# Sixteen DMA engines, eight neighbouring rows each: another division of every input load

## Chip, cores and metric

The kernel runs on all 8 cores of one Trainium2 chip, every core with its own inputs and outputs and no exchange between cores. The metric is device time in microseconds of the slowest core. Each core computes with TensorE (matmuls into PSUM) and VectorE (multiplies out of PSUM into SBUF); transfers between DRAM and SBUF run on 16 DMA engines of the core, issued by SP (loads) and ScalarE's queue (the small table, and the stores).

## Reference

For 30 fields of 128 features and a batch of 512, every pair of fields has its own 128 x 128 matrix. The result of a pair is the projection of the first field times the second field, element by element:

```python
pairs = np.array(list(combinations(range(F), 2)))      # 435 pairs, F = 30
v_i = feature_emb[:, idx_i]                            # (512, 435, 128)
v_j = feature_emb[:, idx_j]
proj = jnp.einsum('bpd,ped->bpe', v_i, W)              # W: (435, 128, 128), float32
return proj * v_j
```

## The kernel before

Everything is float32. The 435 pairs are divided over 8 cores: 54 whole pairs each (a *step*) and one pair of which a core does half the batch. On a core 13 fields (*slots*) are held in SBUF, each as 128 features on the partitions by 512 batch columns; a step's matrix is another 128 columns. The tensor `inputs` has 13,696 columns on 128 partitions, and holds all of it in the order in which it is needed.

It comes in eight loads, issued by SP one after another with no wait between them. `LOADS` says which slots and how many steps' matrices a load brings: ((0,), 1), ((1, 2), 2), ((3,), 3), ((4,), 3), ((5, 6), 9), ((7, 8), 11), ((9, 10), 13), ((11, 12), 12). So the steps before which a new load must have landed are 0, 1, 3, 6, 9, 18, 29 and 42. In DRAM each load is a block of its own, laid out by the host: 128 rows, row p for partition p, rows one behind the other.

TensorE first runs six matmuls over zeros (L175), waits for the table of column numbers, and then takes the 54 steps in order (L184). A float32 matmul of 128 x 512 shows as two instructions in the trace, called half matmuls here. A step writes one of eight PSUM banks and waits for the multiply of eight steps ago. VectorE multiplies each bank by the second field into `results` (L202). The half pair is last (L188, L206).

ScalarE's queue issues fourteen stores (L168) of four steps each, 1 MB, and a last smaller one. Before the first of them it waits for load 5 (`STORES_AFTER = 5`), then for the multiplies of each store's steps. Every semaphore of a load counts to 16.

Of the kernel before, what the change touches and what calls it, by code (L numbers as in the profile page):

```python
# [12 lines left out]
DIM = 128  # L13
# [44 lines left out]
STEPS = sum(n for _, n in LOADS)  # L58
STORES = (4,) * 13 + (2,)
STORES_AFTER = 5  # L60

WARM_UP = 6

# [49 lines left out]
def build(nc, in_dram, table_dram, out_dram):  # L113
    with ExitStack() as ctx:  # L114
# [21 lines left out]
        def words(engine, first):  # L136

            _, got = nc.values_load_multi_w_load_instructions(
                table[0:1, first:first + WORDS], engines=(engine,), min_val=0, max_val=(INPUT_COLS << 16) - 1,
                skip_runtime_bounds_check_because=IN_RANGE)  # L140
            return list(got)
# [7 lines left out]
        @block.sync  # L149
        def _(sp):  # L150
            for k in range(len(LOADS)):
                a, b = LOAD_COL[k], LOAD_END[k]
                block_of = in_dram[DIM * a:DIM * b].rearrange("(p c) -> p c", p=DIM)
                sp.dma_start(inputs[:, a:b], block_of).then_inc(loaded[k], 16)

        @block.scalar
        def _(act):
            act.dma_start(table[:, :], table_dram[:, :]).then_inc(table_loaded, 16)


            act.wait_ge(loaded[STORES_AFTER], 16)
            for g in range(len(STORES)):
# [102 lines left out]
```

## Time and profile before

| | us |
|---|---|
| median of 3 runs | 69.75 (69.35 to 70.08) |
| the profiled execution, whole | 69.83 |
| its slowest core's span (core 1) | 68.1 |
| its fastest core's span (core 6) | 65.4 |
| TensorE busy on core 1 | 61.3 (90%) |
| VectorE busy on core 1 | 37.8 (56%) |
| moved by DMA on core 1 | 7.01 MB in, 14.29 MB out, mean 313 GB/s |

The profile is of one execution; the span runs from a core's first instruction to its last, and the whole time has 1.73 us more than the longest span. Busy shares are averages over the span, and TensorE's hold for core 1 alone; other cores are busy with it for 51 to 60 us. The granted clock is the mean share of full speed that TensorE was given; it differs from core to core.

### The profile page before, as it was taken

How to read it: one execution, taken by the hardware profiler on the slowest of the kernel's cores; microseconds unless marked ns; L12 is line 12 of the kernel's file. 1: busy time of each engine (PE TensorE's matmuls, PEld its weight loads, DVE VectorE, ACT ScalarE, POOL GpSimd, SP SyncE). 2: the span in 40 equal slices, each digit the busy share in tenths (PEclk: the TensorE clock that was granted, in tenths of full speed). 3: DMA queues.
4: the chain of work that ended last, by engine and by line, in shares of the span. 5: the costliest groups of instructions: out<-in, count | busy, mean ns of one | idle time of the engine just before them, and what ended most of it. 6: DMA issues, size and time to landing. Idle time of an engine off the chain costs nothing.

```text
span 68.1 us, 532 instructions; the slowest of 8 cores (65.4 to 68.1 us)
## 1 busy us (share of the span) xinstructions
PE 61.3 (90%) x122; PEld 27.1 (40%) x122; DVE 37.8 (56%) x56; POOL 0.2 (0%) x4
## 2 busy tenths in 40 slices
PE   3938999999999999999999999999999999999500
PEld 3912244444443344334433443344434443444100
DVE  0000417877567576685675765756657667566700
POOL 1000000000000000000000000000000000000000
PEclk9999999998888888888888888888888888888887
DMA  0799999999999999999999999999999595590994
GB/s 0 206 203 265 265 341 333 298 330 341 308 341 335 346 398 424 419 390 323 347 361 332 371 342 352 347 371 361 347 337 356 202 390 236 212 404 0 438 386 178
DMA packets 3172, 21.33 MB, mean 313 GB/s; under 512 B 354, under 2 KB 354, under 8 KB 994
## 3 DMA queue, kind: packets, MB, share of 16 engines
q10 hardware_dynamic: 2018, 14.29, 56.4%
q1 hardware_dynamic: 1152, 7.01, 33.4%
q8 instruction: 1, 0.02, 0.1%
q14 instruction: 1, 0.01, 0.0%
HBM read 7.01 MB, written 14.29 MB: 313 GB/s over the span
## 4 chain that ended last, share of the span: by engine, by line
PE 85%; DMA 5%; issue 2%; DVEq 1%; DVE 1%
PE projections L184 85%; DMA inputs<-in_dram 5%; DVE results L202 1%; DVEq L114 1%; DVEq L202 0%; DVEq L206 0%
## 5 line engine op out<-in xcount | busy, mean ns | idle before, releaser
L184 PE MATMUL projections<-inputs 128*128 x108 | 57.8, 706 | 1.6 <-issue 1.4
L202 DVE TENSOR_TENSOR results<-projections,inputs 128x512 f32<-128x512 f32 x54 | 37.3, 691 | 25.9 <-PE projections L184 25.5
L184 PEld LDWEIGHTS projections<-inputs 128*128 128x128 f32 x108 | 24.0, 225 | 34.7 <-issue 34.7
L175 PE MATMUL projections<-zeros 128*128 128x128 f32 x12 | 2.9, 434 | 1.0 <-DVE zeros L193 1.0
L175 PEld LDWEIGHTS projections<-zeros 128*128 128x128 f32 x12 | 2.6, 329 | 1.0 <-DVE zeros L193 1.0
L188 PE MATMUL projections<-inputs 128*128 x2 | 0.7, 438 | 0.0
L188 PEld LDWEIGHTS projections<-inputs 128*128 128x128 f32 x2 | 0.4, 222 | 0.6 <-issue 0.6
L193 DVE MEMSET zeros<- 128x128 f32 x1 | 0.2, 165 | 0.8 <-PEq L245 0.8
L206 DVE TENSOR_TENSOR results<-projections,inputs 128x256 f32<-128x256 f32 x1 | 0.4, 414 | 0.0
L245 POOL MEMSET const-bfloat16-1.0<- 128x1 bf16 x1 | 0.1, 102 | 0.0
L245 POOL MEMSET const-uint8-127<- 128x1 uint8 x1 | 0.1, 101 | 0.0
L245 POOL MEMSET const-float32-0.0<- 128x1 f32 x1 | 0.1, 99 | 0.2 <-issue 0.2
L245 POOL MEMSET const-float32-1.0<- 128x1 f32 x1 | 0.1, 98 | 0.0
## 6 DMA issues: line engine op xcount, KB each, us to landing
out_dram<-results ACTq DMA_DIRECT2D x13, 1024.0 KB, 10.6
inputs<-in_dram SPq DMA_DIRECT2D x2, 1344.0 KB, 21.3
inputs<-in_dram SPq DMA_DIRECT2D x1, 1216.0 KB, 15.7
inputs<-in_dram SPq DMA_DIRECT2D x1, 1088.0 KB, 12.6
inputs<-in_dram SPq DMA_DIRECT2D x2, 448.0 KB, 8.2
inputs<-in_dram SPq DMA_DIRECT2D x1, 640.0 KB, 6.3
out_dram<-results ACTq DMA_DIRECT2D x1, 640.0 KB, 3.1
inputs<-in_dram SPq DMA_DIRECT2D x1, 320.0 KB, 3.5
```

The lines of the kernel that those rows point to most:

```text
L114: with ExitStack() as ctx:
L175: pe.matmul(bank(BANKS - 1)[:, 0:DIM], zeros[:, :], zeros[:, :], start=True, stop=True)
L184: pe.matmul(bank(t), weight(t), column(word, t, BATCH), start=True, stop=True).then_inc(projected, 1)
L188: pe.matmul(bank(STEPS)[:, 0:HALF], weight(STEPS), column(word, STEPS, HALF), start=True, stop=True).then_inc(projected, 1)
L193: dve.memset(zeros[:, :], 0.0).then_inc(warm_up_zeroed, 1)
L202: dve.tensor_tensor(results[:, t * BATCH:(t + 1) * BATCH], bank(t), column(word, t, BATCH), ALU.mult).then_inc(multiplied, 1)
L206: dve.tensor_tensor(results[:, STEPS * BATCH:RESULT_COLS], bank(STEPS)[:, 0:HALF], column(word, STEPS, HALF), ALU.mult).then_inc(multiplie ...
L245: nc = bacc.Bacc("TRN2", target_bir_lowering=False, num_devices=CORES)
```

## The change

The block of a load is read through another pattern, and the host lays the rows out in another order so that every partition still receives its own data. Before, DRAM row p goes to partition p. After, partition 8e + r receives DRAM row 16r + e: the DRAM side is given as 16 runs (index e) of 8 rows (index r), with rows of one run sixteen rows apart, and the SBUF side stays `inputs[:, a:b]`, partitions 0 to 127 in order.

```diff
+ENGINES = 16
...
             for k in range(len(LOADS)):
                 a, b = LOAD_COL[k], LOAD_END[k]
-                block_of = in_dram[DIM * a:DIM * b].rearrange("(p c) -> p c", p=DIM)
+                block_of = in_dram[DIM * a:DIM * b].rearrange("(r e c) -> e r c", e=ENGINES, r=DIM // ENGINES)
                 sp.dma_start(inputs[:, a:b], block_of).then_inc(loaded[k], 16)
...
-            blocks.append(np.concatenate(parts, axis=1).reshape(-1))
+
+            rows = np.concatenate(parts, axis=1).reshape(ENGINES, DIM // ENGINES, -1)
+            blocks.append(rows.transpose(1, 0, 2).reshape(-1))
```

The only engine whose instructions differ is SP. These are its rows before, the eight loads with partitions by columns; line 154 issues them:

```order
L154 DMA inputs<-in_dram 128x640
L154 DMA inputs<-in_dram 128x1280
L154 DMA inputs<-in_dram 128x896 x2
L154 DMA inputs<-in_dram 128x2176
L154 DMA inputs<-in_dram 128x2432
L154 DMA inputs<-in_dram 128x2688 x2
```

And these are SP's rows in the changed kernel, where the same line is 158:

```order
L158 DMA inputs<-in_dram 128x1x640
L158 DMA inputs<-in_dram 128x1x1280
L158 DMA inputs<-in_dram 128x1x896 x2
L158 DMA inputs<-in_dram 128x1x2176
L158 DMA inputs<-in_dram 128x1x2432
L158 DMA inputs<-in_dram 128x1x2688 x2
```

Number, order and sizes are the same; each instruction's pattern has three dimensions instead of two (16 x 8 x columns on the DRAM side). On TensorE, VectorE, ScalarE's queue and GpSimd only line numbers differ.

## Rows read from the trace of the kernel before

**Rows 1.** Table of cores: span, mean granted TensorE clock.

```profile
core 0: 66.4 us, clock 0.843
core 1: 68.1 us, clock 0.852
...
core 5: 66.6 us, clock 0.936
core 6: 65.4 us, clock 0.950
```

**Rows 2.** Chain that ended last, core 1, first part: start us, us, what.

```profile
0.73 3.50 DMA inputs<-in_dram
4.23 1.19 issue
5.42 2.07 PE projections L184 x2
7.49 0.11 issue
7.60 55.78 PE projections L184 x106
```

**Rows 3.** Stretches of core 1: window, length, busy (x instructions), granted clock, DMA share, GB/s.

```profile
1.20:4.00 2.80, 2.78 (x12) 2.48 (x12) 0.00 (x0) 0.00 (x0) 1.00 0.79 209
4.00:8.00 4.00, 2.47 (x3) 0.92 (x4) 0.20 (x1) 0.00 (x0) 1.00 0.94 221
8.00:12.00 4.00, 4.00 (x8) 1.71 (x8) 2.08 (x4) 0.00 (x0) 1.00 0.99 324
...
24.00:30.00 6.00, 6.00 (x12) 2.48 (x12) 3.82 (x7) 0.00 (x0) 0.81 1.02 420
30.00:40.00 10.00, 10.00 (x20) 4.23 (x19) 6.73 (x10) 0.00 (x0) 0.81 1.01 346
```

**Rows 4.** Stretches of core 5, the same columns.

```profile
30.00:40.00 10.00, 10.00 (x25) 4.38 (x24) 8.14 (x12) 0.00 (x0) 1.00 1.01 350
...
50.00:60.00 10.00, 5.18 (x14) 2.14 (x12) 4.95 (x8) 0.00 (x0) 0.90 1.01 352
60.00:68.00 8.00, 0.00 (x0) 0.00 (x0) 0.00 (x0) 0.00 (x0) 0.50 0.54 197
```

**Rows 5.** Page of core 1: GB/s in 40 slices; the load queue's packets, MB, share.

```profile
GB/s 0 206 203 265 265 341 333 298 330 341 308 341 335 346 398 424 419 390 323 347 361 332 371 342 352 347 371 361 347 337 356 202 390 236 212 404 0 438 386 178
...
q1 hardware_dynamic: 1152, 7.01, 33.4%
```

**Rows 6.** SP's issues on core 1: ns min/median/max, first and last start.

```profile
L154 SPq DMA_DIRECT2D inputs<-in_dram x8: 366/454/862, 0.7 to 4.3; - x8
```

**Rows 7.** Page of core 1, issues: KB each, us to landing.

```profile
inputs<-in_dram SPq DMA_DIRECT2D x1, 1216.0 KB, 15.7
...
inputs<-in_dram SPq DMA_DIRECT2D x1, 320.0 KB, 3.5
```

**Rows 8.** Stores: ns min/median/max, first and last start; core 1, then core 5.

```profile
L168 ACTq DMA_DIRECT2D out_dram<-results x14: 338/338/747, 18.8 to 64.6; - x14
...
L168 ACTq DMA_DIRECT2D out_dram<-results x14: 338/338/626, 18.4 to 56.0; - x14
```

**Rows 9.** Chain that ended last, core 0, first part.

```profile
1.16 5.84 DMA inputs<-in_dram
7.00 0.16 issue
7.16 54.28 PE projections L184 x106
```

**Rows 10.** TensorE of core 1 in order of time: start, us, instructions.

```profile
5.42 14.88 PE L184 MATMUL projections<-inputs 128*128 x26 [1.45 <-issue]
```

## Prediction

> **What bounds the kernel now.** I read the table of cores first. The time is that of the slowest core: the profiled execution took 69.83 us, 1.73 more than the span of core 1, 68.1 us, and the median of the three runs shown, 69.75, lies 0.08 below it. Core 1 is 1.5 us behind core 5 and about 2 behind the rest, and cores 0 and 1 are granted a lower TensorE clock, 0.843 and 0.852 [rows 1]. So two paths have to be followed, one for each kind of core.
>
> On core 1 the chain of waits shows TensorE at the end of everything: load 0 lands at 4.23, the first matmul starts 1.19 later, the second step at 7.60, and from there 106 half matmuls run without a gap for 55.78 us [rows 2]. The stretches say why this is long: at a granted clock of 0.81, 20 half matmuls fit in 10 us (30:40), where core 5 at 1.00 does 25 [rows 3, 4]. This path sees the loads only at its start, through load 0 and load 1.
>
> On core 5, as on the other cores with the faster clock, the end is set by the DMA engines: TensorE and VectorE are done before 56 us, while the DMA share stays at 1.01 at 350 GB/s until past 60, and the last store is issued at 56.0 in a span of 66.6 [rows 1, 4, 8]. ScalarE's queue waits for load 5 before the first store, which starts at 18.4 there and 18.8 on core 1 [rows 8]. From then on the engines are never free, so each microsecond by which load 5 comes later is a microsecond at the end of this path. It has 68.1 - 66.6 = 1.5 us of slack against core 1.
>
> **What stays.** TensorE, VectorE and ScalarE run the same instructions in the same order. The bytes and the rows are the same: eight loads of 128 rows, 7.01 MB in 1152 packets (1024 rows and 16 small ones for each load) [rows 5]. I expect the same counts after. The permutation is undone on the host, outside the measured time. All this I cost at zero.
>
> **Edit 1: the shape of SP's eight instructions.** They now carry a pattern with one dimension more. No row shows what such a one costs to issue. The nearest rows are the eight issues of now: 366 ns the shortest, 454 the median, 862 the longest [rows 6], so the bounds are 0 and 0.862 - 0.366 = +0.50 us each; below zero I exclude, as nothing gets simpler. Only load 0's counts in full: all eight are issued by 5.2 us (4.46 us of issuing from 0.73, the chain and the issue row) while the last of them lands beyond 20, so the seven later ones hide behind packets already queued; without that cover, eight times 0.5 would delay load 5 by six of them, 3 us. I take +0.1 (median less shortest) on load 0, and keep +0.5 for the range.
>
> **Edit 2: who carries which row.** This is the term that decides. Two things change at once. In SBUF, each engine is now bound to eight neighbouring partitions; the old pattern, 128 rows on both sides, left the division to the hardware. In DRAM, an engine that read rows one after another now reads every sixteenth, so that the sixteen engines together read neighbouring rows.
>
> What the trace shows of the way into SBUF: the highest rate of a slice is 438 GB/s [rows 5], 27 GB/s for each of 16 engines, and over 24:30, loads and stores mixed, 420 [rows 3]. In the load-only stretch 8:12 it is 324. So today each engine has a way of its own that takes some 27 GB/s. If the new division makes engines share these ways two by two, loads alone fall to 438 / 2 = 219 GB/s while the two of a pair are in step. That is the lower bound by this mechanism; the upper bound is 324, nothing lost, or 350, what the stores alone reach in 30:40 [rows 4], if the order in DRAM helps.
>
> The Trainium skill (SBUF — State Buffer, Door 1: The DMA port swizzle) says that partitions p and p + 32 lie on one port, four neighbours together, and (DMA: Bandwidth & Descriptors, The descriptor swizzle) that a plain 128-partition transfer gives engine 0 partitions 0-3 and 32-35, and so on, one port for each engine. By that rule, engine 0 with 0-7 and engine 4 with 32-39 would meet on one port, and the sum would be the 219 of above; by the rows alone it could be 324. No row of before names an engine's partitions.
>
> Now the price. Up to the landing of load 5 the columns are 640 + 1280 + 896 + 896 + 2176 + 2432 = 8320, times 128 rows and 4 bytes, 4.26 MB. By 4.0 us core 1 has moved 2.8 x 209 = 0.59 MB, by 8.0 another 4 x 221 = 0.88 [rows 3]. The other 2.79 MB at 321 GB/s (8:12 and a little below) would end at 16.7; load 5 lands about 18.5 (15.7 after its issue near 2.8, and the first store starts at 18.8 [rows 7, 8]), since load 6's packets are already among its last ones: 1.8 us, 0.58 MB. At 219 the 3.67 MB after 4.0 take 16.8 us, to 20.8, and the lag 0.58 / 0.219 = 2.6: 23.4. Full sharing costs 23.4 - 18.5 = +4.9 us; no sharing, 0. I take +2.1, somewhat under the middle: 4:8 runs at 221 as it is, so a cap there costs nothing on top, and two engines meet only while they are in the same half of their eight rows, while packets of uneven length (7.01 MB in 33.4% of 16 x 68.1 us is 19 GB/s an engine, well under 27 [rows 5]) let them drift apart.
>
> **The DMA path:** core 5, 66.6 + 2.1 = 68.7; on other cores, at 65.4 to 66.4, less. After load 5 the same 2.75 MB of loads and 14.29 MB of stores are left, and the engines have no gap in which to catch up.
>
> **The TensorE path:** load 0 is 320 KB [rows 7]: 0.75 us at 438, 1.5 at 219, so +0.75 in full and +0.4 by half, and 0.1 from edit 1. On core 1 part of it is hidden, as TensorE started 1.19 us after the landing; if this cover is gone it is all paid. Load 1 gates step 1: on core 0 TensorE waited for it until 7.16, on core 1 it was just in time behind step 0 [rows 2, 9]. I take +0.5 in sum: 68.6. Load 4 is not next: it has to be there before the nineteenth half matmul, which starts near 20.3 - 8 x 0.53 = 16.1 on core 1 [rows 10], and with 3.01 MB it would come at 4.0 + 2.42 / 0.219 = 15.1 and some lag at the full cap, some 13.5 and lag without: a wait of about 1 us at the bad end of the range, none in the middle. Load 5 has until beyond 25.
>
> Both paths end near 68.7; the slower of eight comes a bit above: 68.8 to 68.9. With 1.73 around it, 70.6 us, 0.8 above the profiled execution and 1.2% above the median.
>
> **Rivals.**
> Nothing moves (0.27). The change then doesn't do what it says: either the hardware had given engine e the partitions 8e to 8e + 7 before as well, or the way in is not what two engines share, and the order in DRAM is a matter of indifference. For it: all packets keep their size. Against it: 420 and 438 GB/s leave little room for any uneven division. Time: 69.8, edit 1 hidden on core 1.
>
> DRAM order helps, faster (0.13). Loads are slow where they start: 209 and 221 GB/s until 8 us, against 324 after [rows 3]. If rows read at once lie side by side and the early packets stall less, load 1 lands up to 1 us sooner: core 0's idle second before 7.16 goes, and the DMA path gains (3.67 MB at 350 in place of 324 and 221) about 1 to 2 us. Core 1 gains only if its first matmul at 5.42 comes sooner, as step 0 ends at 7.49 and not load 1 holds it. It decides from the point where the first matmul starts before about 4.7, as on the cores that wait on data. Time: 69.0.
>
> DRAM order hurts (0.10). Sixteen engines in neighbouring rows get in each other's way in DRAM rather than in SBUF: the rate of the load-only stretch falls from 324 towards the 221 of 4:8. The price is as for sharing, 70.0 to 72.5, say 71.0; what tells it apart is that the slowdown would also depend on the length of a row.
>
> **How the numbers follow.** The forecast, ways shared in part, has 0.50. A measurement of this kernel can tell about 1% from no change, that is 69.05 and 70.45. Of the forecast's 0.50, 0.37 lie above 70.45 and 0.13 between (TensorE's path alone hardly touched, the two engines of a pair drifted apart early). Nothing moves: 0.24 same, 0.03 slower (edit 1 at its bound). DRAM helps: 0.09 faster, 0.04 same. DRAM hurts: 0.07 slower, 0.03 same. Sum: faster 0.09, same 0.44, slower 0.47. The range: the low end is the helping case's, 69.1; the high end is full sharing, 66.6 + 4.9 + 1.73 = 73.2, of which the last tenth is given up: 72.8.
>
> **What the profile after would show.** Right: the load-only stretch 8:16 at 220 to 290 GB/s instead of 324; the load queue's share of the 16 engines clearly above 33.4% for the same 7.01 MB; the first store at 20 to 22 instead of 18.4; spans of cores 2 to 7 at 67 to 69; TensorE's gapless run on core 1 starting near 8.1 and still 55.8 long. Issues of SP: a shortest one near 0.45. Wrong: 8:16 at 320 or more and the first store at 18.5 (nothing moves); load 1 landing before 6 (DRAM helps). The prediction also falls if the granted clock of cores 0 and 1 is another, as 0.01 of clock is worth about 0.7 us on their path.

## The result and the profile after

The changed kernel takes 76.67 us (median of 10 runs, 76.13 to 78.02) against 69.76 us for the kernel before (10 runs, 69.02 to 70.15) on the same chip. The ratio is 1.099, with a 95% interval of 1.093 to 1.105: slower, by 6.9 us. The forecast was 70.6 us, with a range to 72.8. The profiled execution took 76.16 us, with a longest span of 74.4 us.

The chips used for the experiments differ by up to 3 us for the same kernel, so every kernel below is compared with the kernel before on its own chip. On three of the four chips some or all of cores 4 to 7 had a lower clock in nearly all executions of the kernel before, which lengthens its time by some per cent, so beside the times stands a span of *cores 0 to 3*, which were spared: the longest of these four, as a median over the executions, and it is the one to go by.

The table of cores, changed kernel, answers to [rows 1]:

```profile
core 0: 73.8 us, clock 0.919
core 1: 74.0 us, clock 0.918
...
core 4: 70.4 us, clock 0.895
core 5: 74.4 us, clock 0.929
```

Cores 0 and 1 are no longer the slow ones: their granted clock has risen from 0.84 and 0.85 to 0.92, and yet they are 7.4 and 5.9 us longer. All eight cores end on the DMA path now: TensorE is done on each before 59.2 us, and the spans are 70.4 to 74.4. Two lines of the page of the slowest core, 5, answer to [rows 5]; the slices are 1.86 us wide:

```profile
GB/s 0 179 242 218 233 233 233 241 228 218 240 236 219 231 214 249 194 394 421 367 352 352 366 352 352 339 344 352 361 348 348 348 348 357 361 357 408 406 212 14
...
q1 hardware_dynamic: 1152, 7.01, 40.5%
```

The 1152 packets and 7.01 MB are as before. From the fourth slice to the sixteenth the rate lies flat at 214 to 249 GB/s, where before, on core 1, it had been 298 and more from the sixth slice on [rows 5]; after one more slice at 194 it jumps to 394. The load queue's share of the engines is 40.5% of 74.4 us instead of 33.4% of 68.1: the mean packet takes 16 x 74.4 x 0.405 / 1152 = 0.418 us instead of 0.316.

Stretches of core 5, first before, then changed (columns as in [rows 3]):

```profile
8.00:12.00 4.00, 4.00 (x7) 1.75 (x8) 1.94 (x3) 0.00 (x0) 1.00 1.03 314
12.00:20.00 8.00, 8.00 (x20) 3.60 (x19) 6.46 (x10) 0.00 (x0) 1.00 1.00 327
20.00:24.00 4.00, 4.00 (x10) 1.72 (x10) 3.23 (x5) 0.00 (x0) 1.00 1.01 358
24.00:30.00 6.00, 6.00 (x15) 2.66 (x14) 4.75 (x7) 0.00 (x0) 1.00 1.01 411
```

```profile
8.00:12.00 4.00, 2.76 (x4) 1.17 (x4) 1.12 (x2) 0.00 (x0) 1.00 1.07 233
12.00:20.00 8.00, 6.21 (x15) 2.59 (x14) 5.10 (x8) 0.00 (x0) 1.00 1.01 230
20.00:24.00 4.00, 4.00 (x10) 1.79 (x10) 2.38 (x4) 0.00 (x0) 1.00 1.02 229
24.00:30.00 6.00, 6.00 (x15) 2.66 (x14) 4.54 (x7) 0.00 (x0) 1.00 1.02 228
30.00:40.00 10.00, 10.00 (x24) 4.37 (x23) 8.23 (x13) 0.00 (x0) 1.00 0.99 353
```

The DMA share is 1.0 in both: the engines were never idle, each packet took longer. This gives an account of core 5. Between 8 and 30 us the changed kernel moves 4 x 81 + 8 x 97 + 4 x 129 + 6 x 183 GB/s times us = 2.7 MB less than before; they are made up at the 351 GB/s of the later stretches, which takes 7.7 us. Core 5's span has grown by 74.4 - 66.6 = 7.8 us. Of these, 1.5 were its slack against core 1, which was the slowest before (68.1); the rest, 6.3, is what the profiled execution has grown by (69.83 to 76.16).

One core stands out, core 4, whose span is 70.4 us:

```profile
12.00:16.00 4.00, 4.00 (x7) 1.58 (x6) 1.75 (x3) 0.00 (x0) 0.68 1.02 280
...
20.00:24.00 4.00, 4.00 (x11) 1.85 (x10) 3.40 (x5) 0.00 (x0) 1.00 1.00 260
```

It moved 260 to 280 GB/s from 8 to 24 us with the same instructions, while the other seven had 228 to 243 in 12:20. So the low rate is not fixed to one value. The time is that of the slowest of eight cores, and a single faster one doesn't shorten it.

SP's issues and the stores on core 5 answer to [rows 6, 8]:

```profile
L158 SPq DMA_DIRECT2D inputs<-in_dram x8: 567/607/2103, 0.7 to 7.3; - x8
```

```profile
L172 ACTq DMA_DIRECT2D out_dram<-results x14: 338/338/440, 25.2 to 59.9; - x14
```

An issue now takes 567 ns at least, 607 in the median, against 366 and 454 on core 1 before [rows 6]. The first store is issued at 25.2 instead of 18.4. And it does not move at once. The DMA queues of core 5 in the stretch from 25.2 to 30.0 us of the changed kernel, in which four stores were issued:

```profile
q1 hardware_dynamic: 116, 1.09, 101.3%
```

Only the load queue (q1) moves; of the store queue there is no line. The kernel before shows the same hold in 18.4 to 22.0 us:

```profile
q1 hardware_dynamic: 120, 1.13, 97.8%
```

The hold goes on a little beyond both windows. Before the first packet of a store some 135 packets of load pass before the change and 140 after it (8 to 9 for each engine). That took 4.0 us before, and now 6.0: the first store packet shows at 22.4 and at 31.2.

Finally TensorE of core 5 in order of time (changed kernel):

```profile
5.00 2.07 PE L188 MATMUL projections<-inputs 128*128 x2 [1.02 <-DMA inputs<-in_dram]
9.24 8.76 PE L188 MATMUL projections<-inputs 128*128 x16 [2.17 <-DMA inputs<-in_dram]
19.79 5.41 PE L188 MATMUL projections<-inputs 128*128 x12 [1.79 <-DMA inputs<-in_dram]
```

It waits three times for loads: for load 0, for load 1 until 9.24, and after 18 half matmuls, that is before step 9, for load 4 until 19.79.

### The profile page after: what moved, and what is told of

The parts are those of the page before. It is cut to its first block, busy times and chain, and to the rows that moved or that the text cites. A ratio compares the mean times of both kernels' runs of the same rounds, so it can differ in the third digit from the quotient of the medians.

```text
span 74.4 us, 532 instructions; the slowest of 8 cores (70.4 to 74.4 us)
## 1 busy us (share of the span) xinstructions
PE 53.1 (71%) x122; PEld 24.1 (32%) x122; DVE 37.8 (51%) x56; POOL 0.2 (0%) x4
## 3 DMA queue, kind: packets, MB, share of 16 engines
q1 hardware_dynamic: 1152, 7.01, 40.5%
HBM read 7.01 MB, written 14.29 MB: 286 GB/s over the span
## 4 chain that ended last, share of the span: by engine, by line
PE 42%; DMA 22%; DVE 9%; SPq 3%; DVEq 2%; issue 2%
PE projections L188 42%; DMA inputs<-in_dram 22%; DVE results L206 9%; SPq L158 3%; DVEq L206 1%; DVEq L118 1%; DVEq L210 0%
## 5 line engine op out<-in xcount | busy, mean ns | idle before, releaser
L188 PE MATMUL projections<-inputs 128*128 x108 | 49.7, 620 | 5.0 <-DMA inputs<-in_dram 5.0
L188 PEld LDWEIGHTS projections<-inputs 128*128 128x128 f32 x108 | 21.1, 198 | 33.1 <-issue 33.0
L192 PE MATMUL projections<-inputs 128*128 x2 | 0.6, 379 | 0.0
L192 PEld LDWEIGHTS projections<-inputs 128*128 128x128 f32 x2 | 0.4, 190 | 0.5 <-issue 0.5
```

What stands on the lines that cost most here:

```text
L188: pe.matmul(bank(t), weight(t), column(word, t, BATCH), start=True, stop=True).then_inc(projected, 1)
L192: pe.matmul(bank(STEPS)[:, 0:HALF], weight(STEPS), column(word, STEPS, HALF), start=True, stop=True).then_inc(projected, 1)
```

## Experiments

The theory after the result (A in the expectations): each engine now writes eight neighbouring partitions, and thereby engines share their ways into SBUF two by two. A *way* is the name used here for whatever carries one engine's data into SBUF; no trace shows it directly. Its rivals: the order of rows in DRAM (B), and the pattern with three dimensions as such (C).

### The division alone, with DRAM's old order

The edit is shown against the changed kernel; the host's layout, which follows it, is left out here and in the next ones:

```diff
-block_of = in_dram[DIM * a:DIM * b].rearrange("(r e c) -> e r c", e=ENGINES, r=DIM // ENGINES)
+block_of = in_dram[144 * a:144 * b].rearrange("(e r c) -> e r c", e=16, r=9)[:, 0:8, :]
...
```

> The new division alone: each load is 16 runs of 8 rows as in the changed kernel, but the 8 rows of a run lie one behind the other in DRAM, as before (an unused ninth row after each run keeps the runs apart). Theory A, engines share their way into SBUF two by two because each now writes eight neighbouring partitions: as slow as the changed kernel, 76 to 77 us, load-only stretch 12:20 at about 230 GB/s, packets of a 10.5 KB row near 750 ns. Theory B, the order of the rows in DRAM slows the reads: about as before, 69.5 to 70.5 us, 320 GB/s, packets near 404 ns. Theory C, issuing patterns of three dimensions is what costs: 76 to 77 us, yet with single packets as short as before.

Measured: 75.70 us (75.39 to 76.55) against 70.89 for before; cores 0 to 3, 73.0 against 66.8. Core 1's stretch 12:20:

```profile
12.00:20.00 8.00, 8.00 (x18) 3.46 (x18) 5.58 (x9) 0.00 (x0) 1.00 1.02 229
```

With rows in DRAM as before, but for the unused ninth one after each run, the rate is that of the changed kernel. In that stretch 211 packets of core 5 make 101.8% of 16 engines, a mean of 16 x 8 x 1.018 / 211 = 0.62 us, where before 294 packets made 100.0%, 0.44 us. So packets are longer, as A says and C does not. Both kernels were then run on one chip.

> The changed kernel once more, on the same chip as the division alone, to see whether its DRAM order adds anything. Theory A with DRAM order indifferent: within 1% of the division alone, 1.07 to 1.08 times before. If neighbouring rows in DRAM cost something besides: 1 to 2 us above the division alone, as the first comparison on another chip (1.10 against 1.07) would have it.

> The division alone once more, beside the changed kernel. Expected again at 1.07 times before.

Measured: 76.66 us (75.69 to 76.93) for the changed kernel, 76.10 us (75.66 to 76.63) for the division alone, 71.77 for before; cores 0 to 3, 74.9, 74.35 and 67.6. The two agree within their scatter: the new order in DRAM adds half a microsecond, if anything. The division carries it.

### A pattern of three dimensions with 128 outermost

```diff
-                block_of = in_dram[DIM * a:DIM * b].rearrange("(p c) -> p c", p=DIM)
-                sp.dma_start(inputs[:, a:b], block_of).then_inc(loaded[k], 16)
+                block_of = in_dram[DIM * a:DIM * b].rearrange("(h p c) -> p h c", h=2, p=DIM)
+                sp.dma_start(inputs[:, a:b].rearrange("p (h c) -> p h c", h=2), block_of).then_inc(loaded[k], 16)
...
```

> A pattern of three dimensions with 128 outermost: each row is taken as two half rows, which in DRAM lie in two blocks, so packets are half as long and twice as many, and the division over engines by partitions is that of before. Theories A and B: near before, 69.5 to 71 us, load-only stretch 300 GB/s or more. Theory C: well above, 74 us or more.

Measured: 72.21 us (71.49 to 72.74) against 70.89, with 318 GB/s in 12:20; cores 0 to 3, 67.3 against 66.8. Some 0.5 to 1.3 us of cost, for twice the packets at half the length, but no fall of the rate: C is out as the cause of the 6.2 us that the division costs on cores 0 to 3.

### Half partitions, half columns, even and odd partitions

Three ways to issue each load as two transfers of the old kind, 16 in all:

```diff
+                for h in (0, 64):
+                    sp.dma_start(inputs[h:h + 64, a:b], block_of[h:h + 64, :]).then_inc(loaded[k], 16)
...
+                for h in (0, m):
+                    sp.dma_start(inputs[:, a + h:a + h + m], block_of[:, h:h + m]).then_inc(loaded[k], 16)
...
+                for h in (0, 1):
+                    sp.dma_start(inputs[h:128:2, a:b], block_of[h:128:2, :]).then_inc(loaded[k], 16)
...
```

Here `m` is half of the load's columns, and the waits on a load count to 32.

> Each load of before is issued as two transfers, partitions 0 to 63 and then 64 to 127; rows and DRAM order as before. Theory A (a way into SBUF belongs to a set of partitions, of which the lower half has only half the ways): loads near 220 to 240 GB/s and 75 to 78 us, though no run pattern is used. Theory B: 70 to 71 us, since DRAM is read as before. Theory C: in proportion to 16 issues, 70 to 72 us.

> The control for the one with half partitions: each load of before is issued as two transfers, left and right half of the columns, all 128 partitions each; 16 issues, rows half as long. Theories A and B: near before, 69.5 to 71 us, load-only stretch 300 GB/s or more. Were 16 issues as such the cost, this one would be as slow as the half partitions.

> A partner to the half partitions: two transfers of 64 partitions for each load again, but the even and the odd ones, so that either reaches all the ways into SBUF. If the half partitions were slow because the lower half has only half the ways, and the division over engines is one way for each: 320 GB/s and 71 to 73 us. If a transfer of 64 partitions is divided in order, four neighbours of its list to an engine (which are the even ones of eight neighbours, hence the same meeting as in the changed kernel): 225 GB/s, 75 to 77 us.

Measured: half partitions 76.10 us (75.84 to 76.98) and half columns 72.17 us (71.16 to 72.65) against 70.89; even and odd 71.08 us (70.25 to 71.88) against 70.21. On cores 0 to 3 that is 74.3 and 67.0 against 66.8, and 67.1 against 66.6. The slowest core's stretch 12:20, half partitions and then even and odd:

```profile
12.00:20.00 8.00, 7.28 (x17) 3.06 (x16) 5.07 (x8) 0.00 (x0) 1.00 1.03 223
```

```profile
12.00:20.00 8.00, 8.00 (x18) 3.43 (x17) 6.04 (x10) 0.00 (x0) 0.92 1.01 330
```

Here the case is clearest: both kernels issue 16 transfers of 64 rows of the same length. Which partitions a transfer reaches is nearly all that differs (with even and odd ones, its DRAM rows are also every second one). A lower and an upper half give 223 GB/s, even and odd ones 330. So the bound lies on the SBUF side, and a half of the partitions has about half of the ways: 223 is just above 438 / 2 = 219. The Trainium skill (SBUF — State Buffer, Door 1: The DMA port swizzle) says so: partitions 0 to 63 reach 8 of 16 ports. By that rule, the traces agree.

The second half of the expectation did not come true: were a transfer of 64 partitions divided in order, four of its list to an engine, even and odd ones would have met as in the changed kernel, at 225 GB/s. So which partitions the hardware gives an engine can't be read off the pattern alone, and for the changed kernel the division by eights remains the inference that fits.

### DRAM order alone, on the old division

```diff
-block_of = in_dram[DIM * a:DIM * b].rearrange("(p c) -> p c", p=DIM)
+block_of = in_dram.rearrange("(p c) -> p c", p=DIM)[:, a:b]
```

> The kernel before with another order in DRAM alone: all loads lie in one array of 128 rows of 13,696 columns, so that the rows of a load are 54,784 bytes apart; pattern, division and packet sizes as before. Theory A: near before, within 1%. Theory B (order in DRAM decides): clearly different, 72 us or more, with the load-only stretch off 320 GB/s.

Measured: 71.22 us (70.71 to 71.81) against 71.77, with 332 GB/s in 12:20; cores 0 to 3, 67.3 against 67.6. A very different placement in DRAM moves the time by under 1%, towards the faster if at all. With the pair above, which bounds the changed kernel's own order, B is out.

### Runs of four rows instead of eight

```diff
-ENGINES = 16
+ENGINES = 32
```

> Like the changed kernel, with 32 runs of 4 rows instead of 16 runs of 8: partition 4q + r receives DRAM row 32r + q. If any split of the DRAM side other than 128 single rows makes the division go by neighbouring partitions (two runs for each engine, again 8e to 8e + 7): 76 to 77 us and 225 to 235 GB/s. If runs of four, which lie within one way into SBUF each, are dealt out one way for each engine: 320 GB/s and 70 to 71 us.

Measured: 69.92 us (69.48 to 70.28) against 68.80; ratio 1.014, interval 1.005 to 1.024. On the same chip the changed kernel had 1.109 (1.098 to 1.120):

> The changed kernel on one chip with the three others of this group, for comparison. 76 to 77 us.

It took 76.80 us (76.08 to 77.51). Queue of core 5, runs of four, stretch 12:20:

```profile
DMA packets 293, 2.63 MB, mean 328 GB/s; under 512 B 31, under 2 KB 31, under 8 KB 31
...
q1 hardware_dynamic: 293, 2.63, 101.7%
```

328 GB/s, as before the change. So it is the run of eight neighbouring partitions, and not a split of the DRAM side or a third dimension as such, that costs the rate. The reading that fits is that runs of four are dealt out to the engines so that each has a way of its own. The trace doesn't name an engine's partitions, so this division is inferred from the rate. What remains is about 1%, which goes with the longer issues (587 ns the shortest, 674 the median on core 2) or with the DRAM order; the two were not separated.

### Out of step

Two copies from DRAM to a scratch tensor, 0.6 MB more, between load 3 and load 4 (what counts and awaits them is left out):

```diff
+if k == 3:
+    for n, first in ((4, 0), (12, 16)):      # n engines, 4 pieces of 9.5 KB each
+        some = in_dram[0:n * 4 * LEAD].rearrange("(e r c) -> e r c", e=n, r=4)
+        sp.dma_start(lead_dram[0:n, first:first + 4, 0:LEAD], some)
...
```

> The changed kernel with two copies more between load 3 and load 4, from DRAM to a scratch tensor in DRAM, which nothing reads: one in 4 parts and one in 12 parts of 4 pieces of 9.5 KB each (0.6 MB in all), which occupy the lowest 4 and the lowest 12 engines. So engines 0 to 3 get a lag of four rows against 4 to 7, and 8 to 11 against 12 to 15. Theory A in its exact form (engines e and e + 4 meet, because they write the same half of their eight partitions at the same time): out of step they hardly meet, the load stretches after the copies rise from 230 to about 300 GB/s, and the time falls from 76.5 to 71 to 74 us in spite of 0.6 MB more. If engines meet in some other way than in step, or if sharing does not depend on step: 230 GB/s remains and the time rises by 1 to 2 us to 77 or 78.

Measured: 80.32 us (78.79 to 81.58), against 76.66 for the changed kernel on that chip; cores 0 to 3, 76.65 against 74.9. Core 1:

```profile
16.00:20.00 4.00, 2.66 (x7) 0.88 (x5) 2.90 (x5) 0.00 (x0) 1.00 1.02 248
20.00:24.00 4.00, 2.13 (x3) 1.10 (x4) 0.00 (x0) 0.00 (x0) 0.69 1.01 236
```

The exact form of A finds no support here: the rate did not rise to 300, and cores 0 to 3 became 1.75 us longer, as the 1.7 us that 0.6 MB take at 351 GB/s would have it. Either a lag put between engines does not last, or it fell between the wrong ones, or sharing costs even out of step; that the copies ran on the engines meant is not shown. Core 4 of the changed kernel, at 260 to 280 GB/s, could be a case of engines out of step, but the trace doesn't show it. This stays open.

### Which loads, and what the first store waits for

The new pattern for loads 0 to 5 alone, and for 6 and 7 alone (`k < 6`, `k >= 6`, the others in the old form):

> The new pattern for loads 0 to 5 alone, 4.26 MB; loads 6 and 7 (2.75 MB) as before. The account of the prediction (only the landing of load 5 counts, since the stores fill the rest): all of the slowdown, about 76 us or 1.07 to 1.10 times before. The account by the end of all loads (engines are busy from start to end, and what matters is when 7.01 MB are through at 230 instead of 320 GB/s): in proportion, 4.2 us above before, 74 us.

> The new pattern for loads 6 and 7 alone, which are issued first to last like the others but mostly move after load 5 has landed. The account of the prediction: hardly slower than before, under 1 us. The account by the end of all loads: 2 to 3 us above before, as the stores do not begin to move for some 4 us after their issue and the loads run at 230 GB/s until then.

Measured against 70.21: the first six 73.76 us (73.71 to 74.67), +3.6; the last two 72.32 us (71.52 to 72.85), +2.1. Cores 0 to 3 have 71.95 and 69.9 against 66.6: +5.4 and +3.3. The split, 62 to 38, is that by bytes (4.26 and 2.75 MB). The prediction's account, by which only the landing of load 5 counts, fails on both: with the first six the stores are issued as late as in the changed kernel (23.1 to 25.8 us over the cores, there 21.7 to 25.2), yet cores 0 to 3 lose 5.4 us and not the 7.6 of the changed kernel (74.55 against 67.0, on another chip), and with the last two they are issued as early as before (17.8 to 19.2, before 17.4 to 18.8), yet they lose 3.3 us.

In the kernel with the first six, loads 6 and 7 have the old pattern. The queue of core 0 from 24 to 26 us, ahead of any store packet:

```profile
q1 hardware_dynamic: 92, 0.86, 102.2%
```

That is 430 GB/s, and the other seven cores had 403 to 425 at the same time. So the 320 to 332 GB/s of the cores in 12:20 before are not the most that loads in the old pattern reach. What holds them there is not shown by any run.

The changed kernel with the first store after load 4, twice, the second time beside the changed kernel:

```diff
-STORES_AFTER = 5
+STORES_AFTER = 4
```

> The changed kernel with the first store waiting for load 4 instead of load 5, so that it is issued near 18.5 instead of 25. If the late start of the stores is what turns the slow loads into time at the end: 1.5 to 3 us faster than the changed kernel, 73.5 to 75 us, with mixed traffic at 350 GB/s or more from 23 us on, and more waiting of TensorE for loads. If the stores queue behind loads that are already issued wherever they start: no change, 76 to 77 us.

> The changed kernel with its first store after load 4, once more, beside the changed kernel itself. If the wait for load 5 is a part of the cost: 1.5 to 2.5 us faster than the changed kernel. If the difference seen before came from the chip: none.

> The kernel before with its first store after load 4. On the DMA path the stores then begin some 3 to 4 us sooner and mixed traffic lasts longer: those cores end about 1 us sooner, while the path of TensorE on slowly clocked cores stays. Time: 0 to 1 us faster than before; slower by up to 1 us if the loads for steps 29 and 42 come too late for that.

Measured: 74.55 us (74.06 to 75.92) against 70.21 on one chip; 74.33 us (74.05 to 75.11) against 76.80 for the changed kernel and 68.80 for before on the other. So the wait for load 5 carries 2.5 of the 8.0 us there. The same edit on the kernel before gives 69.72 us, ratio 1.016 (1.006 to 1.026): a little slower, not up to 1 us faster as forecast, so it was not simply a better place for the wait. Here too load packets go first. On core 6 of the second chip the first store is issued at 18.9 instead of 24.0 and, after 147 packets of load, its first packet shows at 24.8. No version tried beats the kernel before beyond the measurement.

## Why the prediction was wrong

**Direction and the place of the bound** were right: the kernel is slower, the bound is on the way into SBUF, the lower rate and the larger share of the load queue were named beforehand, and the DRAM order was rightly held to matter less. That engines share two by two fits the rates, but is inferred. What follows missed.

**The size of the sharing** was the first step that failed. The lower bound was 219 GB/s and the upper 324. The prediction took +2.1 us, under the middle, for two reasons. One was that uneven packets would let two engines drift apart. Measured on the slowest core are 228 to 233 GB/s from 8 to 30 us, 4 to 6% above the floor, and the attempt to drive engines apart did not lift the rate. Only core 4 had a rate as the middle would have it, 260 to 280, and its span is 70.4; but the time is that of the slowest core. The other reason, that 4:8 runs at 221 as it is, was already in the +4.9, whose sum takes the same 4 us at nearly that rate in both cases. With the full +4.9 us the prediction's own sum has 73.2, above its range.

**The lag of load 5** was the second. The sum let 0.58 MB of later loads pass before load 5 has landed, with or without sharing, which makes 2.6 us at 219 GB/s. When core 5 issued its first store, 4.84 MB had come in before the change and 5.29 MB after it, against 4.26 MB up to load 5: the 0.58 MB have become 1.03 MB, or 4.5 us at 229 GB/s. Load 5 thus came not 4.9 us later, but 6.8 on core 5 (18.4 to 25.2) and 5.9 on core 1 (18.8 to 24.7). By the prediction's own path, 66.6 + 6.8 + 1.73 = 75.1.

**"After load 5 the same is left, with no gap to catch up"** was the third. On core 5 it seems worth only another 1.0 us (7.8 of span for 6.8 of delay), but that is luck: the two kernels with a part of the loads in the new pattern show the path to be wrong. The DMA engines were indeed never idle, but that was the wrong test. Loads 6 and 7 move at the lower rate too (+3.3 us alone on cores 0 to 3), and the stores are held back behind some 140 load packets after their first issue, at the lower rate 6.0 us instead of 4.0. Before, the stretch in which loads and stores mix had run at 411 to 420 GB/s. The two stretches were there to be read: the first store issued at 18.4, and rates above 400 only in 24:30 [rows 3, 8]. The sum should have gone by bytes not moved until the loads are through.

**Edit 1, the issue,** was sized at +0.1 on load 0, within 0 to +0.5. Measured: the shortest rose by 0.20 us, the median by 0.15. In the bounds, and at most a small part of the miss: the kernel with runs of four has this cost and is 1.1 us above before in all.

**The TensorE path:** taken at +0.5 us. On core 5 TensorE waited for load 4 before step 9 until 19.8; the prediction called that "a wait of about 1 us at the bad end". It was 1.8 us and did not set the end, since the stores did. On core 1 no gapless run from 8.1 came about: TensorE waited until 8.53 and again until 19.58. Its clock was not the same either, 0.92 instead of 0.85, which the prediction had named as what would make it fall; so its old bound had gone by itself.

**The rivals.** "Nothing moves" is refuted by the rate. "DRAM order helps" and "hurts" are both bounded by the pair on one chip (76.66 and 76.10) and by the long pitch (71.22 against 71.77) to under 1%. Of the profile's signs named as right, the load-only rate of 220 to 290 came true, at its low end, and the share of the load queue; others went beyond: the first store at 25.2 instead of 20 to 22, spans of 70 to 74 instead of 67 to 69, the shortest issue at 0.57 instead of 0.45 us.

## What to carry to other kernels

The way a pattern splits the partitions mattered here far more than which DRAM rows it reads: 16 runs of eight neighbouring partitions moved 230 GB/s, 128 single rows or 32 runs of four 320 to 330. A busy share of 1.0 doesn't say that a transfer is at its best; read GB/s beside it, and packets times duration. When a rate falls, count the bytes not moved until the slow phase ends and divide by the rate at which they are made up; when a cost lies between two bounds and no row speaks for the middle, take the bound of the mechanism, all the more if the slowest of eight cores sets the time.

## What the runs showed of the hardware that was not expected

- The first packets of the store queue came only after some 8 to 9 packets for each engine of the load queue: over the eight cores 131 to 146 packets in 3.7 to 4.1 us before, 127 to 142 in 5.2 to 6.2 us with the change. That is about one load's share of an engine, 1152 / (8 x 16) = 9. The count stays while the time follows the rate, so a slow queue delays the other one too.
- Two transfers of 64 partitions each: 223 GB/s for lower and upper half, 330 GB/s for even and odd.
- An issue on SP takes 366 ns at the shortest for 128 whole rows, 567 to 587 for the split DRAM side, and 521 to 530 for 64 partitions.
- Loads alone in the old pattern: 320 to 332 GB/s in 12:20 of the kernel before over its eight cores, but 403 to 430 in 24:26 of the kernel whose first six loads had the new pattern.
- The granted clock of cores 0 and 1 was 0.84 and 0.85 in the profiled execution of before, in which TensorE ran on core 1 without a gap from the second step on, and 0.87 to 0.94 in all executions of the changed kernel on that chip, in which it waited for loads. Waiting alone doesn't explain it: on another chip cores 4 to 7 had a mean of 0.85 before and of 0.83 with the division alone. The cause stays open.
